# Reading split q and k back from DRAM in three steps in place of two halves

## What was changed

The loop over two halves becomes a loop over three ranges of head groups: group 0, group 1, and groups 2 and 3. A step again reads both q tiles and both halves of K, so there are 12 transfers an attention: 4 of 96 KB, 4 of 96 KB and 4 of 192 KB. In the first two steps a row is 2,048 bytes and not 4,096. Each step has its own semaphore. Matmul 0 of the first pass waits for the first step, matmul 16 for the second and matmul 32 for the third. The planned times of the reads, which order them among the other element's transfers on SyncE, run from A_READ to A_READ + 3.5, before to A_READ + 3.0.

```diff
+READS = ((0, 1), (1, 2), (2, 4))
@@ attention_sp
-    for half in range(2):
+    for i, (g0, g1) in enumerate(READS):
+        p0, p1 = g0 * GH // 2, g1 * GH // 2
         for s in range(2):
-            yield A_READ + 2.0 * half + 1.0 * s
-            if l == 0 and half == 0:
+            yield A_READ + 1.4 * i + 0.7 * s
+            if l == 0 and i == 0:
                 sp.wait_ge(k.qk_set.sem, k.qk_set_at)
             sp.wait_ge(k.parts_written[s].sem, k.parts_written[s].at(l, 3 * 16))
             for e in range(2):
-                tile, pairs = (k.Q[e], k.K)[s], HP // 2
-                rows = tile[HALF * e:HALF * e + SLOT, half * pairs:(half + 1) * pairs, :]
+                rows = (k.Q[e], k.K)[s][HALF * e:HALF * e + SLOT, p0:p1, :]
                 sp.dma_start(rows.rearrange("p h t -> p (h t)"),
-                             k.parts_dram[s, :, :, e, half * pairs * S:(half + 1) * pairs * S].rearrange("j d x -> (j d) x"))\
-                    .then_inc(k.qk_loaded[half].sem, 16)
+                             k.parts_dram[s, :, :, e, p0 * S:p1 * S].rearrange("j d x -> (j d) x"))\
+                    .then_inc(k.qk_loaded[i].sem, 16)
@@ attention_pe, maxima()
-                if n % (TILES // 2) == 0:
-                    half = k.qk_loaded[n // (TILES // 2)]
-                    pe.wait_ge(half.sem, half.at(l, 4 * 16))
+                for loaded, (g0, _) in zip(k.qk_loaded, READS):
+                    if n == g0 * GROUP_TILES:
+                        pe.wait_ge(loaded.sem, loaded.at(l, 4 * 16))
@@ batch_tiles
-    k.qk_loaded = [count(f"qk_loaded_{half}", 4 * 16) for half in range(2)]
+    k.qk_loaded = [count(f"qk_loaded_{g0}", 4 * 16) for g0, _ in READS]
```

## The computation

```python
q = (x @ wq.T).reshape(b, s, HEADS, HEAD_DIM)   # HEADS 16, HEAD_DIM 8, s 512
k = (x @ wk.T).reshape(b, s, HEADS, HEAD_DIM)
v = (x @ wv.T).reshape(b, s, HEADS, HEAD_DIM)
q = _apply_rope(_rms_norm(q, q_norm_w), rope_cos, rope_sin) / math.sqrt(HEAD_DIM)
k = _apply_rope(_rms_norm(k, k_norm_w), rope_cos, rope_sin)
scores = jnp.einsum('bqhd,bkhd->bhqk', q, k)
attn = jax.nn.softmax(scores, axis=-1)
out = jnp.einsum('bhqk,bkhd->bqhd', attn, v).reshape(b, s, HIDDEN)
return out @ wo.T
```

## The kernel as it stood

| what | before |
|---|---|
| median of 3 runs | 743.55 us (741.14 to 746.67) |
| profiled execution, its own time | 745.24 us |
| its span, slowest core (core 5) | 743.4 us; cores 728.9 to 743.4 us |
| PE busy | 552.7 us (74%) |
| DVE busy | 556.1 us (75%) |
| ACT busy | 349.8 us (47%) |
| mean granted clock of TensorE, core 5 | 0.860 |
| K<-parts, Q<-parts | 24 transfers each, 192 KB each |

### One profiled run, no edit

How to read it: one execution, slowest core, us unless ns; L and a number is a source line. 1 busy time by engine, 2 the same in 40 slices (tenths; PEclk the granted TensorE clock), 3 DMA queues, 4 the chain that set the end, 5 groups by cost and what they waited for, 6 DMA issues and landing times.

```text
span 743.4 us, 8206 instructions; the slowest of 8 cores (728.9 to 743.4 us)
## 1 busy us (share of the span) xinstructions
PE 552.7 (74%) x2723; PEld 242.6 (33%) x2723; DVE 556.1 (75%) x1117; ACT 349.8 (47%) x619; POOL 136.6 (18%) x147
## 2 busy tenths in 40 slices
PE   3159698889954797799886858386457998998665
PEld 1102122324321532232332636276213322322235
DVE  5958876867476989487846968996878786773696
ACT  2104565575830265566777323531111476667421
POOL 3700430000120011000003631454210200000111
PEclk9556989999975889999999998678666899999787
DMA  6430041000044001600007000700060042000000
GB/s 139 86 85 1 1 127 46 1 2 1 1 111 89 0 2 37 134 2 2 1 2 227 1 0 1 227 1 0 26 144 2 0 108 64 2 1 1 1 0 28
DMA packets 22889, 31.71 MB, mean 43 GB/s; under 512 B 5280, under 2 KB 19616, under 8 KB 22336
## 3 DMA queue, kind: packets, MB, share of 16 engines
q1 hardware_dynamic: 22848, 31.20, 16.9%
HBM read 20.97 MB, written 10.03 MB: 42 GB/s over the span
## 4 chain that ended last, share of the span: by engine, by line
PE 43%; DVE 32%; DMA 9%; issue 7%; ACT 5%; SPq 2%; POOL 1%; ACTq 0%; DVEq 0%; POOLq 0%
PE ps L439 11%; DVE nm L626 9%; PE ps L397 9%; PE ps_core L416 9%; DMA K<-parts 5%; DMA parts<-work 3%; DVE ps L914 3%; DVE work L208 2%; PE ps L370 2%; DVE work L920 2%; PE ps L680 2%; ACT work L518 2%; DVE work L991 1%; PE ps L689 1%; PE ps L697 1%
## 5 line engine op out<-in xcount | busy, mean ns | idle before, releaser
L626 DVE TENSOR_REDUCE nm<-ps 128x1 f32<-128x512 f32 x384 | 250.5, 684 | 91.4 <-PE ps L397 89.4
L518 ACT ACTIVATE work<-ps_core 128x512 f32<-128x512 f32 x384 | 215.7, 597 | 122.7 <-PE ps_core L416 120.5
L397 PE MATMUL ps<-K,Q 112*128 112x512 bf16 x384 | 164.2, 432 | 64.5 <-DMA K<-parts 32.7
L416 PE MATMUL ps_core<-Q,K 114*128 114x512 bf16 x384 | 150.3, 401 | 15.4 <-ACT work L518 10.6
L439 PE MATMUL ps<-work,vx 128*16 128x512 f32 x768 | 106.3, 627 | 2.1 <-ACT work L518 1.9
L397 PEld LDWEIGHTS ps<-K,Q 112*128 112x128 bf16 x384 | 37.9, 100 | 158.8 <-DVE nm L626 103.8
L198 POOL TENSOR_SCALAR ln_var<-ln_mv 128x4 f32<-128x4 f32 x22 | 4.8, 218 | 405.1 <-DVE ln_mv L190 337.3
L416 PEld LDWEIGHTS ps_core<-Q,K 114*128 114x128 bf16 x384 | 36.4, 99 | 119.5 <-ACT work L518 82.7
L920 DVE TENSOR_TENSOR_SCAN work<-work,ps 128x512 f32<-128x512 f32 x32 | 39.0, 1218 | 0.9
L499 ACT ACTIVATE maxT<-ps 8x512 bf16<-8x512 bf16 x24 | 14.1, 586 | 51.0 <-PE ps L403 51.0
L856 ACT ACTIVATE work<-work,s_A 128x512 f32<-128x512 f32 x32 | 22.4, 720 | 21.3 <-DVE work L920 21.2
(11 more groups left out here) (183 smaller groups left out, 766.0 us busy)
## 6 DMA issues: line engine op xcount, KB each, us to landing
parts<-work SPq DMA_DIRECT2D x12, 384.0 KB, 4.2
Q<-parts SPq DMA_DIRECT2D x24, 192.0 KB, 5.1
K<-parts SPq DMA_DIRECT2D x24, 192.0 KB, 5.8
work<-c_rows SPq DMA_DIRECT2D x2, 2048.0 KB, 12.4
parts<-work SPq DMA_DIRECT2D x12, 256.0 KB, 4.2
s_csx<-c_rows SPq DMA_DIRECT2D x2, 1536.0 KB, 16.4
parts<-work SPq DMA_DIRECT2D x12, 128.0 KB, 3.7
Q<-maxT SPq DMA_DIRECT2D x96, 2.0 KB
```

The source lines that it names most:

```text
L397: pe.matmul(k.bank(f % 2), k.Q[h // HP][0:PRODUCTS, h % HP, t * P:(t + 1) * P], k.K[0:PRODUCTS, h % HP, :], start=True, stop=True).then_in ...
L416: pe.matmul(k.core_bank(n % CORE_BANKS), k.K[0:ROWS, h % HP, kt * P:(kt + 1) * P], k.Q[h // HP][0:ROWS, h % HP, :], start=True, stop=True) ...
L518: act.activation(k.pr[:, u % PROBS, :], k.core_bank(u % CORE_BANKS), ACT.Exp, scale=SOFTMAX_SCALE)\
L626: dve.tensor_reduce(k.nm[:, t, g, place:place + 1], k.bank(max_bank("scores", n)), AX_X, ALU.max)\
```

## Measured

Run time went down by 1.5%.

| | before | after |
|---|---|---|
| median | 743.46 us (741.14 to 746.67, 4 runs) | 732.6 us (729.12, 732.21, 732.99 and 764.4) |
| ratio to before | | 0.985, 95% interval 0.980 to 0.990 |
| profiled execution, its own time | 745.24 us | 729.12 us |
| slowest core's span | 743.4 us (core 5) | 727.2 us (core 3) |
| mean span of the 8 cores | 734.8 us | 723.7 us |

The time fell by 1.5%, about 11 us.

The account below looks back on a forecast made before the run. Each of six attentions' score passes was taken to wait for the read back; starting 1.8 to 2.1 us earlier gives 11 to 12 us, about two thirds reaching the end: 743.5 less 8 is 735.5 us, range 729 to 743.

Parts of the forecast that it names:

- the read back bounds the start of the score pass: Start of each attention's score pass: it waits for the read back, 5% of the last-ending chain, about 37 us for six attentions.
- half the bytes land 1.8 to 2.1 us earlier: First read step of each attention: four transfers of half the size let the score pass start 1.8 to 2.1 us earlier.
- group 1 will be in time: First score pass: group 1 is needed 16 matmuls later, lands about 2 us after group 0; its wait should not bind.
- about two thirds of the sum reach the end, 8 us: End of the kernel: of 11 to 12 us over six attentions, about 8 us remain, as other work soon takes over.
- the row maxima may be held back by the longer run of issues and the 1.5 MB ahead: SyncE and queues: reads delay the other element's row maxima, 1.7 us at each of six, about 746 us; chance of slower 0.05.

## Afterwards

### Why the prediction was right, and where a term was off

The prediction was 735.5 us, range 729 to 743; measured were 732.6 us.

**The main cause.** The time fell because the first score matmul of each attention waits for a quarter of q and k and not for half, so the score pass starts earlier: in the first attention 2.6 us earlier on the mean of the 8 cores, counted from the first read's issue. PE's wait for the read back fell from 27.2 to 15.0 us on the mean of the 8 cores, and the mean span fell by 11.1 us. With the same three steps in the same order, but the first matmul made to wait for two of them, the gain was gone: ratio 1.009 to the kernel before. With three quarters of q and k in the first step, and 8 transfers as before, the kernel took 757.5 us, ratio 1.018. So a quarter less ahead of the first matmul made the kernel 11 us faster, and a quarter more made it 15 us slower. Over the eight kernels that were profiled, the mean span follows the sum of PE's waits for the read back and for the row maxima: 17.9 us of waits go with 723.7 us, 28.4 (the kernel before) with 734.8, 34.6 with 744.0, 40.8 with 750.3.

**The step "the read back bounds the start of the score pass"** held. In the kernel before, the chain of work that ended last spent 5% of the span on these transfers, and in the kernel after they are no longer among the chain's largest lines.

**The step "half the bytes land 1.8 to 2.1 us earlier"** held and was a little small. In the first attention it is 4.75 us from the first issue to the first matmul against 6.9 us on the slowest cores, so 2.2 us, and 2.6 us on the mean of the cores.

**The step "group 1 will be in time"** held: on no core did PE wait at matmul 16, where group 1 is first used. It mattered more than the forecast saw. Eight transfers of 96 KB bring the first half later than four of 192 KB: by 0.5 us in the first attention on the mean of the cores, and PE waited 6.7 us more in six attentions, 1.1 us on their average, when its first matmul was made to wait for both steps. In the change a later group 1 costs PE nothing, as 16 matmuls of work stand ahead of its first use.

**The step "about two thirds of the sum reach the end, 8 us"** was the mis-sized term. The measured gain was about 11 us (0.985 of 743.5; the interval 0.980 to 0.990 allows 7 to 15), near the whole gross sum of 11 to 12 us. The reason given for the discount, that some attentions of the second element have little wait to give, was sound: on the mean of the cores its three had 1.3, 0.7 and 1.0 us and gave all of it, 3.0 us together, about half of three even shares. But the first element's three gave 9.3 us (2.2, 4.2 and 2.8), more than even shares. So the sum of six equal terms was not what happened, and that the total came near it was in part luck. Some 2 us of those 9.3 are not net either, as the next step shows.

**The rival step "the row maxima may be held back by the longer run of issues and the 1.5 MB ahead"** came true in a small part, and its first half was not what did it. PE's wait for the row maxima rose from 1.1 to 2.9 us, by 2.1 us near 115 us, where the second element's first attention has its reads ahead of them. Three kernels tell the parts of this wait apart. With eight issues in place of twelve for the same 1.5 MB (a quarter first, then the rest in one step) it was 2.5 us, so the number of issues does not make it. With 768 KB of the reads put behind the row maxima it was gone on all cores, so the data ahead is part of the cause. With all twelve reads ahead, but the first matmul waiting for two steps, no core waited there: the data ahead costs something only where PE comes early enough. Taking this wait away did not lower the time, as PE then waited 3.9 us more for the read backs, about 2.5 us of it at the first element's next one. The Trainium skill, "DMA: Bandwidth & Descriptors", section "Two DMAs through the same engine are not ordered", says that within one queue of one DMA engine descriptors start in order, while they are pipelined. The trace agrees as far as it goes: the four row maxima transfers of 2 KB were issued from 110.69 us on and released PE only at 115.99 us, and 768 KB of reads had been issued in the 2 us before them.

**What the prediction did not see** is that the diff's new planned times change one place in SyncE's order: in the second element's second attention the first element's row maxima now stand ahead of the last two K transfers. In the kernel before, five cores waited for them there, 0.5 us on the mean of the eight; in the change none does. With three steps and the old place, seven cores waited there, 1.2 us on the mean, and the ratio was 0.992; with group 0 first and the rest in one step, which also has the old place, all eight waited, 1.9 us on the mean, and the ratio was 0.992 too. With the new place alone, without the split, the ratio was 1.001. So the place has no measurable worth by itself; it keeps PE, now early, from a wait that was mostly hidden while the score pass started late. What it is worth beside the split stays open: 0.7 us by the profiled executions, 3 us by the mean spans of all runs, about 5 us by the timed ratios, whose intervals touch. With the old place the earlier start alone gave 0.992 (0.989 to 0.995), so about half of the gain or more is its own.

### What to carry to other kernels

Where a pass starts on data that is read in a few large transfers, size the first step by what the first stretch of work needs, not by an even split; the later steps have that stretch's time to land. A split costs issues and some landing time (here 0.42 us an issue, and on the average 1.1 us more wait where the first half was awaited in eight transfers), so it pays only where the added time falls behind work. And look at what stands in the same queue ahead of small transfers that another stream waits for: once that stream comes earlier, they may bind where they did not before. Their place in the order can be moved, though here a wait removed in one place came up again at the next read back.

### What the runs showed of the hardware

In these kernels the span grew by a little more than PE's waits did. From the kernel with the shortest waits to the one with the longest (three quarters of q and k in the first step), the waits grew by 22.9 us and the mean span by 26.6 us. In the first read's gap, 38 to 43 us of the kernel before, no engine was busy and TensorE's granted clock was 0.50, its lower level of 1.2 GHz:

```profile
38.00:43.00 5.00, 0.00 (x0) 0.00 (x0) 0.00 (x0) 0.00 (x0) 0.00 (x0) 0.50 0.95 212
```

This is the windows view: stretch and length, busy time of PE, its weight loads, DVE, ACT and POOL, then granted clock, share of the DMA engines and GB/s. The mean granted clock of the 8 cores was 0.869 before, 0.875 with the change and 0.859 with three quarters of q and k in the first step. That the clock makes up the difference is an argument from these figures; no run took it by itself.
